# Gate and down projection with tokens as the stationary operand, a choice of the expert in five steps, and weight copies in other places of five hand-written queues

## Chip, cores and metric

One Trainium2 chip, all 8 NeuronCores. Each core runs the same program on two of the 16 sequences, without exchange between cores. The metric is the device time of the slowest core in microseconds (us). A core has five engines with queues of their own: TensorE (PE; its weight loads are listed as PEld), VectorE (DVE), ScalarE (ACT), GpSimd (POOL) and SyncE (SP), which issues the DMAs.

## What is computed

```python
x = x + tanh(g_xattn) * attention(layernorm(x), ctx, mask)
x = x + tanh(g_ffn) * ffn(layernorm(x))

def attention(x, context, mask):           # x, context: 16 x 256 x 256; 16 heads of 64
    q, k, v = heads(x @ Wq), heads(context @ Wk), heads(context @ Wv)
    sim = where(mask, q @ k.T / 8, -max)   # then
    attn = softmax(clip(sim, -5, 5))
    return (attn @ v) @ Wo + bo

def ffn(x):                                # 8 experts, LoRA of rank 4 on one shared pair wi, wo
    top1 = argmax(x @ gate_W.T + gate_b)
    base = x @ wi_W.T + wi_b               # 256 -> 1024
    # for the expert i = top1 of each token:
    return relu(base + (x @ lora_A[i].T) @ lora_B[i].T) @ wo_W.T + wo_b
```

All of it is float32. The kernel gets that precision out of TensorE's faster fp32r matmuls by writing each operand as a sum: hi, the operand rounded to fp32r, and lo, the rest. A product is then three matmuls: hi x hi, hi x lo, lo x hi.

## The kernel before

A core handles its two sequences as batches 0 and 1. Every piece of work is a step with a name, a batch and an index, as `scores 1.4`; five strings (TENSOR_ORDER, SCALAR_ORDER, VECTOR_ORDER, GPSIMD_ORDER, SYNC_ORDER) give each engine's steps in the order in which its queue runs them, and semaphores join them. An engine waits at the head of its queue, so everything behind a waiting step waits too. Batch 1's first steps are mixed in with batch 0's later ones.

The steps, with the lines that the profile shows:

- Weights: SP loads a piece (`w:`), one engine rounds it to hi (`hi:`, L513), one subtracts to get lo (`lo:`, L464 on GpSimd, L793 on VectorE). wq and wk have four pieces, wv, wo, wi, wf and lora two, gate one. wi and wf reuse the load buffers of wq and wk. The buffers of inter lie over load buffers too, so `up` on VectorE also waits for lo of wf.
- Activations: `x_stats`, `x_rstd`, `x_norm` normalise; `xT` turns x on TensorE (L608), ScalarE takes hi out of PSUM (L513) and VectorE lo (L793). `ctx` splits the context, which arrives turned.
- `q`, `k` (four groups of four heads) and `v` (four pieces): twelve or six matmuls on TensorE (L678, L693, L707) into one of two PSUM banks g_ps, which are used in turn; hi and lo are taken out by ScalarE and VectorE, and the lo frees the bank.
- `scores` (L641) of a pair of heads goes into s_ps; `clip` (VectorE, L903) masks and clips; `probs` on ScalarE takes the exponential twice (L528 to hi, L529 in full), `probs` on GpSimd the lo (L489); `apply` (L661) multiplies with v, and its third product needs that lo. `den` (ScalarE, L535 and L536) copies the denominators, `norm` (VectorE, L823 to L831) inverts them and scales; `o` splits the result of two pairs (L513, L470). `apply` of pair k waits for `norm` of pair k - 2.
- `wo` (L722) projects, `x2` (L951) adds the residual, `x2_stats`, `x2_rstd`, `x2_norm` normalise, `x2T` turns.
- `gateT` (L736): gate_w (40 columns: 8 gate logits and 32 down-projection columns of LoRA) is the stationary operand and the 256 tokens move, so the result is 40 x 256. ScalarE copies it to SBUF and `gate` (L743) turns it back with an identity matmul in float32, tokens on partitions. `choose` (VectorE, L838 to L864) finds the first greatest logit of each token in eight steps and leaves only the chosen expert's four down-projection values, split, in down_s. `downT` (L749) turns them.
- `up` (L764, four groups), `add_lora` (L772) adds the chosen expert's part and the bias to the same bank, ReLU and split (L513, L966), `y` (L784) projects down and is added to the residual (L973), `store` writes it out.

A `fill` is two idle matmuls that keep TensorE busy before x has arrived.

## Time and profile before

| | us |
|---|---|
| median of 3 runs | 134.35 |
| lowest, highest | 133.76, 135.5 |
| the profiled execution | 134.26 |
| its span, slowest core | 132.5 |
| spans of the 8 cores | 131.8 to 132.5 |
| busy: PE, PEld, DVE, ACT, POOL | 123.5, 114.0, 96.1, 85.0, 78.6 |

The span runs from the first to the last instruction of a core; 1.76 us of the execution's time lie around it. Matmuls are pipelined and each is shown with a length of some 0.28 us although the next starts earlier, so the distance between two starts tells what a matmul costs. "Idle before" is the time in which the engine had nothing running, with what ended it. Granted TensorE clock: 1.0 (2.4 GHz) throughout.

### The profile page before, as it was taken

What the parts mean: (1) busy time and instruction counts of PE and PEld (TensorE: products, weight loads), DVE (VectorE), ACT (ScalarE), POOL (GpSimd) and SP (SyncE); (2) the same over time, 40 slices, a digit from 0 to 9 for tenths busy, and PEclk for the clock granted to TensorE, in tenths of its full rate; (3) what the DMA queues carried; (4) which work ended last, traced back from release to release, by engine and by line L of the source; (5) the groups of instructions that cost most, each with busy time, mean ns of one, the idle gap of its engine ahead of it and who ended that gap; (6) DMA issues with size and microseconds to landing.
All of it is one profiled execution on the core that took longest, in us unless ns stands there. A gap on an engine that the chain in (4) does not pass through costs nothing.

```text
span 132.5 us, 2659 instructions; the slowest of 8 cores (131.8 to 132.5 us)
## 1 busy us (share of the span) xinstructions
PE 123.5 (93%) x1002; PEld 114.0 (86%) x1002; DVE 96.1 (73%) x208; ACT 85.0 (64%) x135; POOL 78.6 (59%) x65
## 2 busy tenths in 40 slices
...
GB/s 116 149 323 317 265 283 229 0 158 186 248 49 2 0 5 0 0 0 148 95 0 48 36 0 2 0 0 5 2 0 0 0 5 0 40 40 5 0 40 40
DMA packets 4332, 9.39 MB, mean 71 GB/s; under 512 B 608, under 2 KB 1120, under 8 KB 4320
## 3 DMA queue, kind: packets, MB, share of 16 engines
...
q14 instruction: 4, 0.03, 0.1%
...
## 4 chain that ended last, share of the span: by engine, by line
PE 49%; ACT 15%; DVE 15%; POOL 7%; issue 6%; DMA 5%; SPq 1%; ACTq 0%; DVEq 0%; POOLq 0%
PE g_ps L678 7%; PE g_ps L784 7%; PE o_ps L661 6%; POOL probs_lo_part L489 5%; PE g_ps L707 5%; PE g_ps L693 5%; PE s_ps L641 5%; DMA x_in<-in_x 5%; PE s_ps L764 4%; PE g_ps L722 4%; ACT probs_hi_part L528 4%; ACT exp_s L529 4%; PE s_ps L722 4%; DVE o_raw L827 2%; DVE den_T L823 2%
## 5 line engine op out<-in xcount | busy, mean ns | idle before, releaser
L489 POOL TENSOR_TENSOR probs_lo_part<-exp_s,probs_hi_part 128x1024 fp32r<-128x1024 f32 x16 | 38.5, 2407 | 13.3 <-ACT exp_s L529 13.2
L903 DVE SCALAR_TENSOR_TENSOR exp_s<-s_ps,bound 128x1024 f32<-128x1024 f32 x16 | 19.5, 1217 | 1.0 <-PE o_ps L661 0.7
L528 ACT ACTIVATE probs_hi_part<-exp_s 128x1024 fp32r<-128x1024 f32 x16 | 16.9, 1053 | 1.5 <-DVE exp_s L903 1.4
L529 ACT ACTIVATE exp_s<-exp_s 128x1024 f32<-128x1024 f32 x16 | 16.7, 1046 | 0.0
L661 PE MATMUL o_ps<-probs_lo_part,v_hi 128*128 128x256 f32 x64 | 10.6, 289 | 0.5 <-POOL probs_lo_part L489 0.4
L470 POOL TENSOR_TENSOR oT_lo<-o_raw,oT_hi 128x512 fp32r<-128x512 f32 x8 | 10.4, 1303 | 0.9 <-ACT oT_hi L513 0.9
L661 PE MATMUL o_ps<-probs_hi_part,v_hi 128*128 128x256 f32 x64 | 10.7, 289 | 0.0
L661 PE MATMUL o_ps<-probs_hi_part,v_lo 128*128 128x256 f32 x64 | 10.2, 282 | 0.0
L661 PEld LDWEIGHTS o_ps<-probs_lo_part,v_hi 128*128 128x128 f32 x64 | 8.7, 191 | 1.1 <-POOL probs_lo_part L489 1.0
L661 PEld LDWEIGHTS o_ps<-probs_hi_part,v_hi 128*128 128x128 f32 x64 | 8.7, 188 | 0.6
L661 PEld LDWEIGHTS o_ps<-probs_hi_part,v_lo 128*128 128x128 f32 x64 | 8.8, 190 | 0.0
L535 ACT ACTIVATE o_raw<-o_ps 64x256 f32<-64x256 f32 x16 | 6.1, 382 | 3.3 <-PE o_ps L661 3.0
L513 ACT ACTIVATE oT_hi<-o_raw 128x512 fp32r<-128x512 f32 x8 | 5.0, 628 | 5.0 <-DVE o_raw L831 5.0
L784 PE MATMUL g_ps<-wf_hi,inter_hi 128*128 128x256 f32 x32 | 8.0, 287 | 0.1
L513 ACT ACTIVATE xT_hi<-g_ps 128x512 fp32r<-128x512 f32 x3 | 1.8, 594 | 9.7 <-PE g_ps L608 9.7
L797 DVE BATCH_NORM_STATS2 stats<-x_in 128x6 f32<-128x256 f32 x6 | 2.4, 418 | 7.7 <-DMA x_in<-in_x 7.7
L784 PE MATMUL g_ps<-wf_lo,inter_hi 128*128 128x256 f32 x32 | 7.8, 283 | 0.0
L641 PE MATMUL s_ps<-qT_hi,kT_hi 64*128 64x256 f32 x64 | 7.8, 311 | 0.0
L823 DVE STREAM_TRANSPOSE den_T<-o_raw 128x256 f32<-128x256 f32 x16 | 7.0, 437 | 1.0 <-ACT o_raw L536 0.9
L457 POOL TENSOR_TENSOR rstd<-var_eps,neg_half 128x2 f32<-128x2 f32 x4 | 2.8, 697 | 8.1 <-DVE var_eps L806 8.1
L464 POOL TENSOR_TENSOR wq_lo<-w_buf,wq_hi 128x512 fp32r<-128x512 f32 x2 | 3.0, 1524 | 7.6 <-ACT wq_hi L513 7.6
L827 DVE STREAM_TRANSPOSE o_raw<-den_inv 128x256 f32<-128x256 f32 x16 | 7.1, 446 | 0.5
...
## 6 DMA issues: line engine op xcount, KB each, us to landing
...
```

Source lines behind the costliest of these rows:

```text
L470: pool.tensor_tensor(oT[1][:, 2 * k:2 * k + 2, :], o_raw[:, s:s + 2, :], as_f32(oT[0][:, 2 * k:2 * k + 2, :]), ALU.subtract).then_inc(o_lo, 1)
L489: pool.tensor_tensor(lo, exp_s[:, k % 2, heads, :, :], as_f32(hi), ALU.subtract) \
L528: act.activation(probs[0][:, k % 2, :, :, :], c, ACT.Exp, scale=SCALE).then_inc(exp_hi, 1)
L529: act.activation(c, c, ACT.Exp, scale=SCALE).then_inc(exp_done, 1)
L641: last = pe.matmul(s_ps[a][:, h, j, :], kT[kp][rows, slot, a, keys], qT[qp][rows, slot, a, :], start=j == 0 and n == 0, stop=j == JC - 1 a ...
L661: last = pe.matmul(o_ps[k % 2][:, h, :], v[vp][:, j, k, h:h + 2, :].rearrange("k a d -> k (a d)"), probs[pp][:, k % 2, h, j, :], start=n = ...
L678: last = pe.matmul(ps[:, T * a:T * a + T], wq[wp][:, c, cols], xT[xp][:, c, :], start=n == a == c == 0, stop=n == 2 and a == 1 and c == KC ...
L722: last = pe.matmul(ps[:, 0:D], oT[op][:, c, 128 * k:128 * k + 128], wo[wp][:, c, :], start=n == c == wp == 0, stop=n == 1 and c == NP - 1)
L784: last = pe.matmul(ps[:, 0:D], inter[ip][:, f, 128 * k:128 * k + 128], wf[wp][:, f, :], start=n == f == wp == 0, stop=n == 1 and f == FC - 1)
L823: dve.transpose(den_T[:, :], o_raw[:, slot, :]).then_inc(den_turned, 1)
L827: dve.transpose(o_raw[:, slot, :].rearrange("p (a b) -> p a b", b=32), den_inv[:, :, None].to_broadcast([128, T // 32, 32])).then_inc(inv_ ...
L903: last = dve.scalar_tensor_tensor(exp_s[:, k % 2, :, :, :].rearrange("p h j t -> p (h j) t"), s_ps[k % 2][:, :, :, :].rearrange("p h j t - ...
```

## The change

Three things are changed. First, the gate and down projection: the turned tokens (128 at a time) become the stationary operand and gate_w's 40 columns move, so that the result has tokens on partitions at once. `gateT`, ScalarE's copy of it and the identity matmuls of `gate` go; `gate` is now twelve small matmuls. Second, `choose` has five waits instead of eight: comparing and ranking are one instruction for each half of the tokens, and the product with the chosen expert is formed straight from the ranks, once into down_s and once into the unsplit buffer. Third, the five orders. The copies of weights stand elsewhere and partly on other engines (lo of wq 0.1, wk 0.3 and gate go from VectorE to GpSimd, lo of wq 0.3 the other way, hi of gate from ScalarE to VectorE), the loads are issued in another order, some steps of the main work change places, and there are two fills instead of three. Semaphores of q_lo, k_lo, v_lo and o_lo are now one for each index; what they stand for is the same, and `apply` waits for two of v_lo by name where it waited for a count. Lines of the orders are shown where they matter to the text.

```diff
 TENSOR_ORDER = (
...
-    "apply 1.3, x2T 0.0, v 1.3, gateT 0.0, scores 1.6, gate 0.0, scores 1.7, apply 1.4, downT 0.0, up 0.0, "
...
-    "add_lora 0.3, wo 1.0, wo 1.1, y 0.0, x2T 1.0, y 0.1, gateT 1.0, up 1.0, gate 1.0, up 1.1, up 1.2, "
...
+    "xT 1.0, apply 0.2, k 1.0, q 1.0, apply 0.3, v 1.0, q 1.1, scores 0.6, scores 0.7, apply 0.4, apply 0.5, "
...
+    "k 1.1, scores 1.0, scores 1.1, v 1.1, apply 0.6, q 1.2, apply 0.7, v 1.2, scores 1.2, scores 1.3, k 1.2, "
...
+    "v 1.3, gate 0.0, scores 1.6, scores 1.7, apply 1.4, downT 0.0, up 0.0, apply 1.5, add_lora 0.0, up 0.1, "
...
+    "x2T 1.0, y 0.1, gate 1.0, up 1.0, up 1.1, up 1.2, downT 1.0, up 1.3, add_lora 1.0, add_lora 1.1, "
...
-    "hi:lora 0.0, den 0.6, hi:wi 0.1, probs 1.0, q 1.2, v 1.2, den 0.7, probs 1.1, k 1.2, o 0.2, o 0.3, k 1.3, "
...
-    "v 1.3, gateT 0.0, o 1.1, probs 1.5, den 1.4, downT 0.0, probs 1.6, den 1.5, up 0.0, probs 1.7, up 0.1, "
-    "den 1.6, den 1.7, up 0.2, o 1.2, up 0.3, o 1.3, x2T 1.0, gateT 1.0, downT 1.0, up 1.0, up 1.1, up 1.2, "
...
+    "hi:wk 0.0, ctx 0.0, hi:wk 0.1, k 0.0, hi:wq 0.0, xT 0.0, hi:wv 0.0, k 0.1, tanh 0.0, hi:wq 0.1, q 0.0, "
...
+    "probs 1.0, v 1.2, probs 1.1, hi:wi 0.0, k 1.2, den 0.7, k 1.3, o 0.2, o 0.3, q 1.3, den 1.0, probs 1.2, "
+    "den 1.1, probs 1.3, o 1.0, den 1.2, hi:wi 0.1, probs 1.4, x2T 0.0, v 1.3, den 1.3, o 1.1, probs 1.5, "
+    "den 1.4, downT 0.0, probs 1.6, den 1.5, up 0.0, probs 1.7, den 1.6, up 0.1, o 1.2, hi:wf 0.1, den 1.7, "
+    "up 0.2, o 1.3, up 0.3, x2T 1.0, downT 1.0, up 1.0, up 1.1, up 1.2, up 1.3")
...
-    "q 0.3, norm 0.1, xT 1.0, clip 0.4, k 1.0, q 1.0, biases 0.0, clip 0.5, norm 0.2, norm 0.3, v 1.0, clip 0.6, "
...
-    "v 1.2, norm 0.6, norm 0.7, k 1.2, clip 1.2, k 1.3, q 1.3, clip 1.3, norm 1.0, x2 0.0, norm 1.1, "
...
-    "choose 0.0, clip 1.6, norm 1.4, clip 1.7, up 0.0, norm 1.5, up 0.1, norm 1.6, norm 1.7, up 0.2, x2 1.0, "
...
+    "bounds 0.0, v 0.0, clip 0.0, v 0.1, lo:wv 0.1, q 0.1, x_stats 1.0, clip 0.1, v 0.2, x_stats 1.1, q 0.2, "
...
+    "xT 1.0, norm 0.1, clip 0.4, k 1.0, biases 0.0, q 1.0, clip 0.5, norm 0.2, norm 0.3, v 1.0, clip 0.6, q 1.1, "
...
+    "norm 0.6, k 1.2, norm 0.7, k 1.3, clip 1.2, q 1.3, clip 1.3, norm 1.0, norm 1.1, x2 0.0, x2 0.1, "
...
+    "choose 0.0, clip 1.6, norm 1.4, clip 1.7, up 0.0, norm 1.5, norm 1.6, up 0.1, norm 1.7, x2 1.0, "
+    "x2_stats 1.0, up 0.2, x2 1.1, x2_stats 1.1, up 0.3, x2_norm 1.0, y 0.0, x2T 1.0, y 0.1, choose 1.0, up 1.0, "
...
 GPSIMD_ORDER = (
-    "lo:wk 0.0, ctx 0.0, x_rstd 0.0, lo:wq 0.2, ones 0.0, probs 0.0, lo:wk 0.2, lo:wq 0.3, x_rstd 1.0, "
-    "probs 0.1, probs 0.2, lo:wo 0.1, ctx 1.0, probs 0.3, o 0.0, probs 0.4, probs 0.5, lo:wf 0.0, o 0.1, "
-    "probs 0.6, probs 0.7, probs 1.0, lo:wi 0.0, o 0.2, probs 1.1, residual 0.0, o 0.3, probs 1.2, probs 1.3, "
-    "x2_rstd 0.0, o 1.0, x2_bias 0.0, lo:wi 0.1, probs 1.4, probs 1.5, probs 1.6, o 1.1, probs 1.7, lo:wf 0.1, "
-    "o 1.2, o 1.3, residual 1.0, x2_rstd 1.0, x2_bias 1.0")
+    "lo:wk 0.0, ctx 0.0, x_rstd 0.0, lo:wq 0.1, ones 0.0, lo:wq 0.2, probs 0.0, lo:wk 0.2, x_rstd 1.0, "
+    "probs 0.1, lo:wk 0.3, lo:gate 0.0, probs 0.2, ctx 1.0, lo:wo 0.1, probs 0.3, o 0.0, probs 0.4, probs 0.5, "
+    "lo:wf 0.0, o 0.1, probs 0.6, probs 0.7, probs 1.0, probs 1.1, residual 0.0, o 0.2, lo:wi 0.0, o 0.3, "
+    "probs 1.2, probs 1.3, x2_rstd 0.0, x2_bias 0.0, o 1.0, probs 1.4, lo:wi 0.1, probs 1.5, o 1.1, probs 1.6, "
+    "probs 1.7, o 1.2, residual 1.0, o 1.3, lo:wf 0.1, x2_rstd 1.0, x2_bias 1.0")
...
 SYNC_ORDER = (
-    "w:wk 0.0, ctx 0.0, x 0.0, w:wq 0.0, w:wk 0.1, w:wv 0.0, w:wq 0.1, w:wq 0.2, smalls 0.0, w:wv 0.1, x 1.0, "
-    "w:wk 0.2, w:wk 0.3, w:wq 0.3, w:gate 0.0, w:wo 0.0, w:wo 0.1, ctx 1.0, w:wi 0.0, w:wi 0.1, w:wf 0.0, "
-    "lora 0.0, lora 0.1, residual 0.0, w:wf 0.1, residual 1.0, store 0.0, store 0.1, store 1.0, store 1.1")
+    "w:wk 0.0, ctx 0.0, x 0.0, w:wk 0.1, w:wq 0.0, w:wv 0.0, smalls 0.0, w:wq 0.1, w:gate 0.0, w:wq 0.2, "
+    "w:wv 0.1, w:wk 0.2, w:wo 0.0, w:wk 0.3, x 1.0, w:wo 0.1, lora 0.0, w:wq 0.3, ctx 1.0, w:wi 0.0, lora 0.1, "
+    "w:wf 0.0, residual 0.0, w:wi 0.1, residual 1.0, w:wf 0.1, store 0.0, store 0.1, store 1.0, store 1.1")
...
+        def events(name, n):
+
+            sems = [ctx.enter_context(nc.semaphore(f"{name}{i}")) for i in range(n)]
+            return sems
...
+            if isinstance(sem, list):
+                at = b * len(sem) + k
+                if at >= 0:
+                    eng.wait_ge(sem[at % len(sem)], at // len(sem) + 1)
+                return
...
-                                       as_f32(oT[0][:, 2 * k:2 * k + 2, :]), ALU.subtract).then_inc(o_lo, 1)
+                                       as_f32(oT[0][:, 2 * k:2 * k + 2, :]), ALU.subtract).then_inc(o_lo[k], 1)
+                elif what.startswith("hi:"):
+                    name = what[3:]
+                    _, _, buf, w = PIECES[name][k]
+                    wait_piece(pool, name, k)
+                    pool.tensor_copy(w[0], buf).then_inc(rounded[name][k], 1)
...
-                elif what == "gateT":
-                    wait(act, gateT_mm, b)
-                    evac(gateT[b], src[0:GA, 0:T], gateT_ready)
...
                         if vp == LO:
-                            wait(pe, v_lo, b, 1 + 2 * (k // (NP // 2)))
+                            for j in range(JC):
+                                wait(pe, v_lo, b, j + 2 * (k // (NP // 2)))
...
-                elif what == "gateT":
+                elif what == "gate":
 
                     wait(pe, x2T_hi, b)
                     wait_split(pe, "gate", [0])
-                    for n, (wp, xp) in enumerate(DATA_LATE):
+                    for n, (xp, wp) in enumerate([(HI, HI), (HI, LO), (LO, HI)]):
                         if xp == LO:
                             wait(pe, x2T_lo, b)
-                        for c in range(KC):
-                            last = pe.matmul(ps[0:GA, 0:T], gate_w[wp][:, c, :], x2T[b][xp][:, c, :],
-                                             start=n == c == 0, stop=n == 2 and c == KC - 1)
-                    last.then_inc(gateT_mm, 1)
-                elif what == "gate":
-
-                    wait(pe, gateT_ready, b)
-                    for i in range(IT):
-                        last = pe.matmul(ps[:, 64 * i:64 * i + GA], gateT[b][:, 128 * i:128 * i + 128],
-                                         ident[0:GA, 0:GA], start=True, stop=True)
+                        for i in range(IT):
+                            for c in range(KC):
+                                last = pe.matmul(ps[:, 64 * i:64 * i + GA],
+                                                 x2T[b][xp][:, c, 128 * i:128 * i + 128], gate_w[wp][:, c, :],
+                                                 start=n == i == c == 0, stop=n == 2 and i == IT - 1 and c == KC - 1)
                     last.then_inc(gate_mm, 1)
...
-                dve.tensor_tensor(ranked[:, :, :], logits[:, :, :], top[:, :, None].to_broadcast([128, IT, E]),
-                                  ALU.is_equal).then_inc(pick, 1)
+
+                for i in range(IT):
+                    last = dve.scalar_tensor_tensor(ranked[:, i, :], logits[:, i, :], top[:, i:i + 1], rank[:, i, :],
+                                                    ALU.is_equal, ALU.mult)
+                last.then_inc(pick, 1)
                 wait(dve, pick, b, 2)
-                dve.tensor_tensor(ranked[:, :, :], ranked[:, :, :], rank[:, :, :], ALU.mult).then_inc(pick, 1)
+                dve.tensor_reduce(first[:, :], ranked[:, :, :], AX.X, ALU.max).then_inc(pick, 1)
                 wait(dve, pick, b, 3)
-                dve.tensor_reduce(first[:, :], ranked[:, :, :], AX.X, ALU.max).then_inc(pick, 1)
-                wait(dve, pick, b, 4)
-                dve.tensor_tensor(chosen[:, :, :], ranked[:, :, :], first[:, :, None].to_broadcast([128, IT, E]),
-                                  ALU.is_equal).then_inc(pick, 1)
-                wait(dve, pick, b, 5)
-                for i in range(IT):
-                    last = dve.tensor_tensor(down[b][:, i, :].rearrange("p (e r) -> p e r", r=R),
-                                             g[:, i, E:GA].rearrange("p (e r) -> p e r", r=R),
-                                             chosen[:, i, :, None].to_broadcast([128, E, R]), ALU.mult)
-                last.then_inc(pick, 1)
-                wait(dve, pick, b, 6)
 
                 wait(dve, downT_mm, b, -1)
                 if b == 0:
                     dve.wait_ge(ones_set, 1)
+
+                def chosen(out_, i):
+
+                    return dve.scalar_tensor_tensor(
+                        out_.rearrange("p (e r) -> p e r", r=R),
+                        ranked[:, i, :, None].to_broadcast([128, E, R]), first[:, i:i + 1],
+                        g[:, i, E:GA].rearrange("p (e r) -> p e r", r=R), ALU.is_equal, ALU.mult)
+
+                for i in range(IT):
+                    chosen(down_s[:, i, 0:ER], i)
+                for i in range(IT):
+                    last = chosen(down[b][:, i, :], i)
+                last.then_inc(pick, 1)
+                wait(dve, pick, b, 4)
                 dve.tensor_copy(down_s[:, :, 2 * ER:3 * ER], down[b][:, :, :])
-                dve.tensor_copy(down_s[:, :, 0:ER], down[b][:, :, :]).then_inc(pick, 1)
-                wait(dve, pick, b, 7)
                 sub(down_s[:, :, ER:2 * ER], down[b][:, :, :], down_s[:, :, 0:ER], down_ready)
...
+                elif what.startswith("hi:"):
+                    name = what[3:]
+                    _, _, buf, w = PIECES[name][k]
+                    wait_piece(dve, name, k)
+                    dve.tensor_copy(w[0], buf).then_inc(rounded[name][k], 1)
```

## Rows read from the trace of the kernel before

**Rows 1.** The profile's page: busy share of each engine; GB/s moved in 40 slices.

```profile
PE 123.5 (93%) x1002; PEld 114.0 (86%) x1002; DVE 96.1 (73%) x208; ACT 85.0 (64%) x135; POOL 78.6 (59%) x65
...
GB/s 116 149 323 317 265 283 229 0 158 186 248 49 2 0 5 0 0 0 148 95 0 48 36 0 2 0 0 5 2 0 0 0 5 0 40 40 5 0 40 40
```

**Rows 2.** The chain of waits: start us, duration us, what (line, instructions).

```profile
1.64 6.00 DMA x_in<-in_x
...
34.40 1.63 PE s_ps L641 x24
```

**Rows 3.** Timeline of TensorE's matmuls: start, us, line, tiles, count [idle, releaser].

```profile
39.05 0.74 PE L693 MATMUL g_ps<-cT_lo,wk_hi 128*128 128x256 f32 x4
39.80 0.74 PE L678 MATMUL g_ps<-xT_hi,wq_hi 128*128 128x256 f32 x4
...
67.77 0.73 PE L678 MATMUL g_ps<-xT_hi,wq_hi 128*128 128x256 f32 x4 [0.68 <-DVE kT_lo L793]
...
83.88 0.43 PE L736 MATMUL g_ps<-x2T_hi,gate_w_hi 128*40 128x256 f32 x2 [0.57 <-DVE x2T_lo L793]
...
89.81 0.41 PE L749 MATMUL g_ps<-ident,down_s 128*128 128x128 f32 x2 [1.17 <-DVE down_s L793]
...
99.39 0.74 PE L661 MATMUL o_ps<-probs_lo_part,v_hi 128*128 128x256 f32 x4 [0.36 <-POOL probs_lo_part L489]
...
103.81 0.39 PE L722 MATMUL s_ps<-wo_hi,oT_hi 128*128 128x256 f32 x1 [0.36 <-ACT oT_hi L513]
```

**Rows 4.** The same view, batch 1's gate projection and its neighbours.

```profile
115.25 0.40 PE L736 MATMUL g_ps<-xT_hi,gate_w_hi 128*40 128x256 f32 x2
...
115.96 0.63 PE L764 MATMUL s_ps<-xT_hi,wi_hi 128*128 128x256 f32 x4
...
117.45 0.64 PE L743 MATMUL g_ps<-ident,c_in 40*128 40x40 f32 x4
118.02 0.74 PE L764 MATMUL s_ps<-xT_hi,wi_hi 128*128 128x256 f32 x4
```

**Rows 5.** Groups by shape: line engine op tiles shapes count | busy, mean ns.

```profile
L743 PEld LDWEIGHTS g_ps<-ident,c_in 40*128 40x128 f32 x4 | 0.5, 186 | 0.1
...
L736 PEld LDWEIGHTS g_ps<-x2T_hi,gate_w_lo 128*40 128x40 f32 x2 | 0.2, 114 | 0.0
```

**Rows 6.** Timeline of VectorE: batch 1's choice of the expert.

```profile
118.12 0.17 DVE L838 TENSOR_TENSOR logits<-g_ps,rows_in 128x16 f32<-128x16 f32 x1 [2.19 <-PE g_ps L743]
...
119.36 0.29 DVE L854 TENSOR_TENSOR c_in<-g_ps,chosen 128x32 f32<-128x32 f32 x2
...
120.02 0.23 DVE L793 TENSOR_TENSOR down_s<-c_in,down_s 128x64 fp32r<-128x64 f32 x1
```

**Rows 7.** Timeline of GpSimd.

```profile
32.99 2.40 POOL L489 TENSOR_TENSOR probs_lo_part<-exp_s,probs_hi_part 128x1024 fp32r<-128x1024 f32 x1 [2.84 <-ACT exp_s L529]
...
37.70 1.29 POOL L474 TENSOR_TENSOR cT_lo<-c_in,cT_hi 128x512 fp32r<-128x512 f32 x1
...
90.21 2.41 POOL L489 TENSOR_TENSOR probs_lo_part<-exp_s,probs_hi_part 128x1024 fp32r<-128x1024 f32 x1 [3.23 <-ACT exp_s L529]
93.31 2.41 POOL L489 TENSOR_TENSOR probs_lo_part<-exp_s,probs_hi_part 128x1024 fp32r<-128x1024 f32 x1 [0.68 <-ACT exp_s L529]
...
103.90 1.30 POOL L470 TENSOR_TENSOR oT_lo<-o_raw,oT_hi 128x512 fp32r<-128x512 f32 x1 [0.38 <-ACT oT_hi L513]
```

**Rows 8.** Timeline of VectorE around the named steps.

```profile
64.94 0.45 DVE L823 STREAM_TRANSPOSE den_T<-o_raw 128x256 f32<-128x256 f32 x1
...
67.03 0.69 DVE L793 TENSOR_TENSOR kT_lo<-g_ps,kT_hi 128x512 fp32r<-128x512 f32 x1
...
78.99 1.23 DVE L903 SCALAR_TENSOR_TENSOR exp_s<-s_ps,bound 128x1024 f32<-128x1024 f32 x1 [0.36 <-PE s_ps L641]
...
108.67 0.48 DVE L951 SCALAR_TENSOR_TENSOR x_in<-s_ps,tgate,x_in 128x256 f32<-128x256 f32 x1 [0.88 <-PE s_ps L722]
```

**Rows 9.** Timeline of ScalarE, the step den 0.7.

```profile
62.13 0.38 ACT L535 ACTIVATE o_raw<-o_ps 64x256 f32<-64x256 f32 x1
```

More of the change, by code:

```diff
@@ L172, in gated_cross_attention_and_lora_ffn @@
         x2T = [pair_of("x2T", [128, KC, T]), xT]
-        gateT = [t[0:GA, 0, 0:T] for t in x2n]
         down = [t[:, 1, 0:IT * ER].rearrange("p (i n) -> p i n", i=IT) for t in x2n]
@@ L213, in gated_cross_attention_and_lora_ffn @@
         x2T_mm = event("x2T_mm", 1)
-        gateT_mm = event("gateT_mm", 1)
         gate_mm = event("gate_mm", 1)
@@ L240, in gated_cross_attention_and_lora_ffn @@
         xT_lo = event("xT_lo", 1)
-        v_lo = event("v_lo", 4)
+        v_lo = events("v_lo", 4)
         clipped = event("clipped", NP)
@@ L252, in gated_cross_attention_and_lora_ffn @@
         x2T_lo = event("x2T_lo", 1)
-        pick = event("pick", 8)
+        pick = event("pick", 5)
         down_ready = event("down_ready", 1)
@@ L292, in as_f32 @@
             return ap.bitcast(F32)
-        FREES = {"q": q_lo, "k": k_lo, "v": v_lo, "xT": xT_lo, "wo": x2_ready, "x2T": x2T_lo, "gateT": gateT_ready,
-                 "gate": down_ready, "downT": downT_ready, "up": inter_lo, "y": y_ready, "scores": clipped}
+        FREES = {"q": q_lo, "k": k_lo, "v": v_lo, "xT": xT_lo, "wo": x2_ready, "x2T": x2T_lo, "gate": down_ready, "downT": downT_ready, "up": inter_lo, "y": y_ready, "scores": clipped}
         def late_bank(what, b, k):
@@ L884, in _ @@
                         sub(w[1], buf, w[0], split[name][k])
+                elif what.startswith("hi:"):
[3 more added lines that the diff above has]
+                    dve.tensor_copy(w[0], buf).then_inc(rounded[name][k], 1)
+                elif what == "o":
+                    wait(dve, wo_mm, b, -1)
+                    wait(dve, o_hi, b, k)
+                    s = 2 * (k % 2)
+                    sub(oT[1][:, 2 * k:2 * k + 2, :], o_raw[:, s:s + 2, :], oT[0][:, 2 * k:2 * k + 2, :], o_lo[k])
                 elif what == "biases":
@@ L934, in _ @@
                     sub(v[1][:, j, cols, 0:3:2, :], src.rearrange("p (a b d) -> p a b d", b=2, d=DH),
-                        v[0][:, j, cols, 0:3:2, :], v_lo)
+                        v[0][:, j, cols, 0:3:2, :], v_lo[k])
                 elif what == "q":
                     wait(dve, q_hi, b, k)
-                    sub(qT[1][:, k % 2, :, :], two, qT[0][:, k % 2, :, :], q_lo)
+                    sub(qT[1][:, k % 2, :, :], two, qT[0][:, k % 2, :, :], q_lo[k])
                 elif what == "k":
                     wait(dve, k_hi, b, k)
-                    sub(kT[1][:, k % 2, :, :], two, kT[0][:, k % 2, :, :], k_lo)
+                    sub(kT[1][:, k % 2, :, :], two, kT[0][:, k % 2, :, :], k_lo[k])
                 elif what == "xT":
```

8 lines of the change are left out of this document (3 added, 5 removed), and 33 rows, old and new, of tables (SCALAR_ORDER, TENSOR_ORDER, VECTOR_ORDER).

## Prediction

> **What bounds the kernel now.** I read the busy shares first: TensorE's matmuls fill 93% of the span [rows 1], more than any other engine by 20 points. So the question is where TensorE stops, and I read its own timeline next, looking only for places where the start of one group lies later than the group before it explains (four 256-column matmuls need 0.47 us, twelve 1.40). There are nine such places worth over 0.15 us, most of them in [rows 3]. Until 10.6 us the kernel waits for x: its transfer alone takes 6.00 us from 1.64 [rows 2], and statistics and normalising follow. The stalls after that: 0.45 us around 39 (a matmul group that would start at 38.88 starts at 39.05, the next at 39.80 instead of 39.52), 0.83 at 67.77, 0.73 at 83.88, 1.32 at 89.81, 0.28 near 92.7, 0.51 at 99.39, 0.6 to 0.75 at 103.81 and just after it, 0.58 near 111.9 and 0.24 before the last output. The sum is some 5.7 us. The printed idle times are smaller because the modelled end of a matmul lies up to 0.16 us behind the moment at which the next could start. This sum is the most that any reordering could win; all other time is matmuls, or bubbles of about 0.1 us where the kind of matmul changes.
>
> **The gate projection (TensorE).** Removed in each batch: six matmuls of 256 columns with a 40-column stationary operand, 0.71 us (115.25 to 115.96), and two float32 matmuls that turn the result, 0.57 us and 0.1 us more in the group behind them (117.45 to 118.02) [rows 4]. With the bubble ahead of them that is 1.47 us in batch 1; in batch 0, where it stands between the scores, I count 1.33 us the same way. Added: twelve matmuls of 40 columns, each with a 128-column stationary operand of its own. No row has exactly this. The nearest are the removed turning matmuls: 40 columns move, 128 are loaded, the load takes 186 ns [rows 5], and four issue in (0.64 - 0.28) / 3 = 0.12 us each [rows 4]. The low bound is 0.07 us, the spacing of the scores' matmuls, which load 128 columns too, but in alternating halves of the rows (24 in 1.63 us) [rows 2]. The high bound is a load that is not overlapped at all and a matmul that waits out its length: 0.28 us. I take 0.12, since those rows share both widths: 12 x 0.12 = 1.44 us. Net: +0.1 us in batch 0, 0 in batch 1. The bounds make it -0.6 to +2.0 us a batch.
> The loads' durations tell that the stationary operand's columns are what is paid: 114 ns with 40 of them, 186 with 128 [rows 5], 0.82 ns a column. The Trainium skill (TensorE: Matmul & The Clock Gate, section LDWEIGHTS) says the same and speaks against this change: a load takes its columns divided by 1.2, whatever the rows, so an estimate from that page is 107 ns for each new load where 33 ns were needed; its sum would be 1.28 us for the twelve instead of my 1.44. The slope of the trace agrees with it.
>
> ScalarE loses the copy of the turned gates in both batches (0.38 us each). In batch 0 it lies in ScalarE's idle time ahead of o 1.1, and in batch 1 behind up 1.0 on TensorE: worth nothing. One fill (two matmuls) less lies ahead of the arrival of x: nothing either.
>
> **The choice of the expert (VectorE).** Before, it takes 118.12 to 120.25 = 2.13 us, eleven instructions in eight dependent steps; a dependent step costs 0.207 us (six from 118.12 to 119.36), a second independent instruction 0.12 [rows 6]. After, it is again eleven instructions, in five waits: sum, maximum (2 x 0.21), two compare-and-multiply (0.12 + 0.21), maximum 0.21, four products (3 x 0.12 + 0.21), copy and difference 0.34 together: 1.87 us. Saved: 0.25 us. In batch 0 it is on the path: down_s is what TensorE waits for at 89.81 [rows 3]. In batch 1 downT stands three up-groups later and the saving is covered. If the fused form costs 0.1 us more an instruction, the saving is gone and 0.3 lost; if nothing extra is paid for the independent ones, 0.6 is saved.
>
> **The order of the queues.** Weight copies are only moved. GpSimd gains wq 0.1 and wk 0.3 (1.3 to 1.5 us each) and the small gate difference, and gives up wq 0.3; VectorE gives up wq 0.1, wk 0.3 and gains wq 0.3. I follow each stall.
> (a) Near 39 TensorE's k 1.0 waits for GpSimd's ctx 1.0, which ran from 37.70 behind the 2.4 us of wo 0.1 [rows 7]. Now ctx 1.0 comes ahead of wo 0.1. What was put ahead instead (wk 0.3 and gate, 1.6 us) fits in the 2.84 us in which GpSimd waited at 32.99 [rows 7]. ctx_lo is there at about 36.4. VectorE now does xT 1.0 ahead of norm 0.1, so q 1.0 doesn't wait either. Gain 0.45.
> (b) At 67.77 TensorE's q 1.3 waits for its bank, which kT_lo of k 1.2 frees; VectorE gets to it only at 67.03, behind norm 0.7 (64.94 to 67.03) [rows 8]. Now k 1.2 comes ahead of norm 0.7: free at about 65.4 on the new clock, gain 0.83. The next late thing is norm 0.7 itself: its copy den 0.7 is moved on ScalarE from 62.13 [rows 9] to behind probs 1.1, wi 0.0 and k 1.2, to about 65. norm 0.7 then ends near 67.6, when apply 1.1 wants it; a loss of 0 to 0.5 us, taken as 0.
> (c) From 75 to 90 VectorE is packed: clip 1.4 begins at 78.99 after 0.36 us of idling [rows 8]. Followed from 67.6 with the same durations, VectorE is free for it at 77.5 and TensorE delivers the scores at 77.4. So (a) and (b) pass through, and the 0.25 us of the choice and about 0.1 of that slack are added, against +0.1 for the gate.
> (d) Near 99 the last apply waits for GpSimd. o 1.1 (1.3 us) now stands ahead of probs 1.6 instead of behind it and uses the 0.68 us of waiting at 93.31, and wi 0.1 (2.4 us) falls into the 3.23 us ahead of 90.21 [rows 7]. The last difference comes 0.68 us earlier against its forerunner, the one before 0.6 us later: stall 0.51 gone, 0.3 new. Gain 0.2.
> (e) wf 0.1 becomes GpSimd's last big piece, behind o 1.3. Behind it VectorE's up 0.2 waits, and behind up 0.2 stand x2 1.1 (next batch's norm) and TensorE's y 0.0 (bank). Take T as the start of o 1.3 on GpSimd, 103.90 [rows 7]: o 1.3 1.3, wf 2.4, up 0.2 0.7 = T + 4.4 (108.3); x2 1.1 started at 108.67 [rows 8] and y 0.0 at 108.46. It fits with 0.15 to 0.35 us to spare, so 0, with a loss of up to 0.3. On ScalarE the first copy of wf 0.1 (1.05 us) now stands ahead of den 1.7, which it lets through at about 98.5, when the last apply is done (98.4): 0 to 0.3 as well.
> (f) SP: wo 0.0, wk 0.2 and wk 0.3 are issued ahead of x 1.0, which lands some 3.4 us later (1 MB at about 300 GB/s [rows 1]), near 20; its statistics stand ahead of clip 0.1 on VectorE, at 22.3: covered. If it landed after 24, scores and exponentials of batch 0 would slip one for one. wi 0.1 now waits behind the residual (about 60 us), wanted at 77; wf 0.1 issues at 67, wanted at 97. Covered. tanh stands on ScalarE ahead of q 0.0 at 13.5; the row of small inputs is two transfers further forward, due by 12.
>
> Sum: 0.45 + 0.83 + 0.25 + 0.1 - 0.1 + 0.2 = 1.73 us. The profiled execution took 134.26, its span 132.5 and 1.76 around it; 134.26 is 0.1 below the median of the three runs, which is nothing beside their spread. 134.26 - 1.73 = 132.5 us, -1.3%, less than the 2% at which a measurement of this kernel can be told from no change.
>
> **Rivals.**
> A, the forecast, small gain: 132.5, own range 131.7 to 133.6. Chance 0.58.
> B, more is won: the small matmuls issue at the scores' 0.07 (-0.6 us in batch 1, partly hidden in batch 0), the stall before x2T 1.0 shrinks, and norm 1.3 and o 1.1 come earlier. For it speaks that some 4 us of stalls are still in my path after the change; a quarter of them gone as well gives 134.26 - 1.73 - 0.6 - 1.0 = 130.9. Against it: VectorE is packed there. Chance 0.24.
> C, the stalls only move. The order trades one tight wait for another: den 0.7 behind wi 0.0 (b), wf 0.1 in front of x2 1.1 (e), and the choice remains the last to come. With (b) giving back 0.5, (e) 0.3 and (d) nothing, the gain is 0.7: 133.6, up to 134.2. Chance 0.12.
> D, slower: the narrow matmuls can't hide their loads. One needs the 186 ns load and then its own run, 0.28 us each. 24 of them cost 6.7 us in place of 2.9 for both batches; 1 us of batch 0's share falls into the wait for down_s that stands there anyway (the choice starts when VectorE is through with norm 1.3), so +2.8 us: 134.26 - 1.73 + 2.8 = 135.3, +0.8%. It decides from 0.12 + 2.7 / 24 = 0.23 us a matmul on. For it: 40 columns leave little time to hide a load. Against: the turning matmuls did it at 0.12 [rows 4]. Chance 0.06. Anything over 136.9 (+2%) would need a late x as well.
>
> **How the numbers follow.** Predicted is A's 132.5. A and C with most of B reach from 130.9 to 134.3. Faster by over 2% means below 131.6: B and the low edge of A, 0.25. Slower by over 2%: 0.03. Within 2%: the rest, 0.72.
>
> **What would show it.** Right: no wait of q 1.3 at about 66 and none of k 1.0 near 38; wo 0.0 starts near 69.0 instead of 70.71 and downT 0.0 near 88.2; from the first logits to down_s 1.87 us; twelve small matmuls in 1.4 us; the last output transfer 1.7 us earlier. Wrong: small matmuls at over 0.2 us; a wait of apply 1.1 or wo for VectorE near 68; a wait of up 0.2 for wf_lo that delays x2 1.1 or y 0.0; clip 0.1 behind the load of x.

## The result and the profile after

The changed kernel takes 133.66 us (median of 20 runs), the kernel before, run beside it, 135.24: ratio 0.9888, 95% interval 0.9858 to 0.9919. It is 1.1% faster, less than the 2% that count as a difference; the prediction had 1.3%. The kernel before was itself 0.9 us slower here than in the three runs that the prediction started from, so its 132.5 us is to be held against 134.26 x 0.9888 = 132.8 us. The profiled execution took 134.72 us.

The page of after, its busy shares and GB/s in 40 slices (answers [rows 1]); TensorE has as many matmul records as before, VectorE one instruction less:

```profile
PE 122.7 (92%) x1002; PEld 113.9 (86%) x1002; DVE 96.2 (72%) x207; ACT 84.2 (63%) x132; POOL 81.5 (61%) x67
...
GB/s 105 193 292 308 324 306 220 7 0 0 9 353 41 2 5 0 0 0 5 219 20 237 5 0 0 0 0 5 2 0 0 0 5 0 39 39 5 0 39 39
```

The page is of the slowest core, 6, which got one weight piece late: its TensorE stood idle for 2.33 us ahead of q 0.0, and xT 0.0 to apply 0.0 took 16.53 us there. All rows of after below are of core 4, with a span of 130.6 us, which is typical of the eight. Since x arrives at another moment in every execution, I compare stretches between landmarks on TensorE, in us. Each landmark is the median of its time on the eight cores of one profile, and a stretch is the difference of two such medians; the last column is of the last kernel under Experiments:

| stretch | before | after | last kernel |
|---|---|---|---|
| xT 0.0 to apply 0.0 | 13.49 | 14.10 | 13.37 |
| apply 0.0 to wo 0.0 | 46.74 | 45.50 | 45.48 |
| wo 0.0 to x2T 0.0 | 10.57 | 10.41 | 10.40 |
| x2T 0.0 to downT 0.0 | 8.52 | 8.47 | 7.09 |
| downT 0.0 to y 0.0 | 18.68 | 18.51 | 19.57 |
| y 0.0 to the last matmul's end | 21.27 | 21.13 | 21.12 |
| apply 0.0 to the last matmul's end | 105.78 | 104.02 | 103.66 |

"The end" below is the last line. Taken core by core, the lines behind apply 0.0 are the same within 0.03 us; the first is 13.39, 13.94 and 13.36. Behind apply 0.0 the change wins 1.76 us, and ahead of it it loses 0.61 (0.55 core by core). TensorE's timeline of after (start, us; in brackets idle time and releaser) shows where:

```profile
22.39 0.74 PE L685 MATMUL g_ps<-xT_hi,wq_hi 128*128 128x256 f32 x4 [0.31 <-DVE qT_lo L795]
...
36.73 0.71 PE L668 MATMUL o_ps<-probs_hi_part,v_hi 128*128 128x256 f32 x4 [0.17 <-issue]
...
66.57 0.63 PE L685 MATMUL g_ps<-xT_hi,wq_hi 128*128 128x256 f32 x4
...
82.30 0.62 PE L744 MATMUL g_ps<-gate_w_hi,x2T_hi 128*128 128x40 f32 x4 [0.47 <-DVE x2T_lo L795]
...
88.31 0.41 PE L751 MATMUL g_ps<-ident,down_s 128*128 128x128 f32 x2 [1.26 <-DVE down_s L795]
...
99.14 0.62 PE L766 MATMUL g_ps<-x2T_hi,wi_hi 128*128 128x256 f32 x3 [0.42 <-DVE inter_lo L983]
...
103.95 0.28 PE L729 MATMUL s_ps<-wo_hi,oT_hi 128*128 128x256 f32 x1
```

Against [rows 3]: q 1.3 (66.57) no longer waits, nor do the groups near 39 or wo (103.95). The waits for x2T_lo and down_s are much as they were (0.47 for 0.57, 1.26 for 1.17). Three stalls are new: q 0.2 at 22.39, apply 0.2 at 36.73 and up 0.3 at 99.14; measured from start to start they are 0.48, 0.36 and 0.58 us. The first begins on VectorE:

```profile
15.26 2.56 DVE L911 TENSOR_SCALAR bound<-rows_in 128x4 f32<-128x4 uint8 x2
16.19 1.63 DVE L795 TENSOR_TENSOR v_lo<-g_ps,v_hi 128x512 fp32r<-128x512 f32 x1
17.86 1.23 DVE L920 SCALAR_TENSOR_TENSOR exp_s<-s_ps,bound 128x1024 f32<-128x1024 f32 x1
```

and beside it GpSimd:

```profile
15.83 0.12 POOL L489 MEMSET down_s<- 128x4 f32 x1
15.87 0.15 POOL L490 MEMSET down_s<- 128x60 f32 x1
15.95 0.96 POOL L491 MEMSET v_hi<- 128x1024 f32 x1
16.84 0.96 POOL L492 MEMSET v_lo<- 128x1024 f32 x1
```

Two tiny instructions on 128x4 elements, `bounds 0.0`, take 2.56 us and end with GpSimd's memsets (17.80). In the kernel before they took 0.24.

The gate projection of batch 1 (answers [rows 4]) and its choice (answers [rows 6]):

```profile
113.61 0.52 PE L744 MATMUL g_ps<-gate_w_hi,xT_hi 128*128 128x40 f32 x4
113.98 0.60 PE L744 MATMUL g_ps<-gate_w_lo,xT_hi 128*128 128x40 f32 x4
114.42 0.60 PE L744 MATMUL g_ps<-gate_w_hi,xT_lo 128*128 128x40 f32 x4
114.87 0.36 PE L766 MATMUL s_ps<-xT_hi,wi_hi 128*128 128x256 f32 x1
```

```profile
115.06 0.17 DVE L840 TENSOR_TENSOR logits<-g_ps,rows_in 128x16 f32<-128x16 f32 x1 [0.76 <-PE g_ps L744]
115.27 0.17 DVE L843 TENSOR_REDUCE top<-logits 128x2 f32<-128x16 f32 x1
115.47 0.37 DVE L847 SCALAR_TENSOR_TENSOR ranked<-logits,top,rank 128x8 f32<-128x8 f32 x2
115.87 0.17 DVE L851 TENSOR_REDUCE first<-ranked 128x2 f32<-128x16 f32 x1
116.08 0.41 DVE L860 SCALAR_TENSOR_TENSOR down_s<-ranked,first,g_ps 128x32 fp32r<-128x32 f32 x2
116.40 0.40 DVE L860 SCALAR_TENSOR_TENSOR c_in<-ranked,first,g_ps 128x32 f32<-128x32 f32 x2
116.83 0.19 DVE L871 CAST down_s<-c_in 128x64 fp32r<-128x64 f32 x1
116.94 0.22 DVE L795 TENSOR_TENSOR down_s<-c_in,down_s 128x64 fp32r<-128x64 f32 x1
```

Twelve small matmuls take 114.87 - 113.61 = 1.26 us, 0.105 each. The choice takes 2.10 us (115.06 to 117.16), where it was 2.13. In batch 0, where TensorE waits for it, it takes 2.20 us (85.97 to 88.17) and took 2.12.

### The profile page after: what moved, and what is told of

The parts are those of the page before. It is cut to its first block, busy times and chain, and to the rows that moved or that the text cites. A ratio compares the mean times of both kernels' runs of the same rounds, so it can differ in the third digit from the quotient of the medians.

```text
span 132.9 us, 2671 instructions; the slowest of 8 cores (129.9 to 132.9 us)
## 1 busy us (share of the span) xinstructions
PE 122.7 (92%) x1002; PEld 113.9 (86%) x1002; DVE 96.2 (72%) x207; ACT 84.2 (63%) x132; POOL 81.5 (61%) x67
## 4 chain that ended last, share of the span: by engine, by line
PE 48%; DVE 17%; POOL 11%; DMA 8%; ACT 6%; issue 6%; SPq 2%; DVEq 0%; POOLq 0%
PE o_ps L668 10%; DMA w_buf<-in_Wv 8%; PE g_ps L786 7%; PE g_ps L685 5%; POOL probs_lo_part L498 5%; PE s_ps L647 5%; PE s_ps L729 4%; PE g_ps L714 4%; PE s_ps L766 4%; PE g_ps L700 4%; DVE exp_s L920 3%; POOL oT_lo L474 2%; DVE bound L911 2%; POOL wi_lo L468 2%; ACT probs_hi_part L537 2%
## 5 line engine op out<-in xcount | busy, mean ns | idle before, releaser
L498 POOL TENSOR_TENSOR probs_lo_part<-exp_s,probs_hi_part 128x1024 fp32r<-128x1024 f32 x16 | 39.3, 2456 | 10.9 <-ACT exp_s L538 10.8
L468 POOL TENSOR_TENSOR wq_lo<-w_buf,wq_hi 128x512 fp32r<-128x512 f32 x2 | 3.6, 1798 | 7.0 <-ACT wq_hi L522 7.0
L685 PE MATMUL g_ps<-xT_hi,wq_hi 128*128 128x256 f32 x32 | 5.4, 290 | 2.6 <-DVE xT_lo L795 2.3
L685 PEld LDWEIGHTS g_ps<-xT_hi,wq_hi 128*128 128x128 f32 x32 | 4.4, 188 | 3.7 <-DVE xT_lo L795 2.5
```

Source lines behind the costliest of these rows:

```text
L468: pool.tensor_tensor(w[1], buf, as_f32(w[0]), ALU.subtract).then_inc(split[name][k], 1)
L498: pool.tensor_tensor(lo, exp_s[:, k % 2, heads, :, :], as_f32(hi), ALU.subtract) \
L685: last = pe.matmul(ps[:, T * a:T * a + T], wq[wp][:, c, cols], xT[xp][:, c, :], start=n == a == c == 0, stop=n == 2 and a == 1 and c == KC ...
```

## Experiments

Each kernel ran beside the kernel before, its ratio is to that, with its 95% interval. Below some 0.5% the ratio tells nothing, and the traces' landmarks decide.

**The new computations alone, on the old orders.** The kernel before with the gate projection of after (twelve small matmuls, and no copy on ScalarE):

```diff
-x2T 0.0, v 1.3, gateT 0.0, scores 1.6, gate 0.0, scores 1.7
+x2T 0.0, v 1.3, gate 0.0, scores 1.6, scores 1.7
```

> The kernel before with the new gate projection alone: twelve small matmuls, no copy by ScalarE, the orders otherwise as before. In the trace of the changed kernel twelve of them take 1.26 us where the old way took 1.47 in batch 1. Theory (the orders carry the gain): 0.1 to 0.4 us less than the kernel before, ratio 0.997 to 0.999. Rival (dropping the copy and the second visit to TensorE is what shortened the path to the choice of the expert): over 0.8 us less, ratio below 0.994, and downT 0.0 over 0.5 us earlier after the first transpose of x.

Ratio 1.0022 (0.9976 to 1.0067), end 105.90. From y 0.0 to the end it is 0.14 us faster (21.13), in batch 0 it loses 0.16 from x2T 0.0 to downT 0.0: worth nothing, and not the 0.1 to 0.4 us that I expected.

The kernel before with the choice in five steps:

```diff
-    dve.tensor_tensor(ranked, logits, top, is_equal)
-    dve.tensor_tensor(ranked, ranked, rank, mult)
+    dve.scalar_tensor_tensor(ranked[i], logits[i], top[i], rank[i], is_equal, mult)
```

> The kernel before with the choice of the expert in five steps alone. Theory (a fused instruction costs 0.2 us and the independent ones don't overlap as copies do): from the first logits to down_s 2.1 to 2.2 us as in the changed kernel, against 2.12 before; time the same, ratio 0.999 to 1.001. My forecast's own term: 1.87 us and 0.25 us less, ratio 0.998, with downT 0.0 0.25 us earlier.

Ratio 0.9988 (0.9946 to 1.0029), end 105.78, as before; the choice takes 2.10 us. The steps are fewer but the instructions aren't, and each fused one takes 0.2 us.

**The orders alone.** The changed kernel with the old projection and choice put back:

```diff
-x2T 0.0, v 1.3, gate 0.0, scores 1.6, scores 1.7
+x2T 0.0, v 1.3, gateT 0.0, scores 1.6, gate 0.0, scores 1.7
 SCALAR_ORDER
+v 1.3, gateT 0.0, den 1.3
```

> The changed kernel with the old gate projection (features stationary, then turned) and the old choice in eight steps put back: the orders of the queues are all that is left of the change. Theory: since each of the two new computations alone was worth nothing on the old orders, all of the gain is the orders': 104.0 to 104.3 us from apply 0.0 to the end, ratio 0.988 to 0.991. Rival: on the new order the shorter choice or the missing turn matters, since the wait ahead of downT 0.0 and the wait ahead of gate 0.0 stand on the path: 0.4 to 0.7 us of the gain are missing, ratio 0.993.

Ratio 0.9945 (0.991 to 0.9979), end 104.75, with 8.97 us from x2T 0.0 to downT 0.0: what the rival named. VectorE's timeline of this run, core 0, shows norm 1.3 waiting for ScalarE:

```profile
84.42 0.45 DVE L837 STREAM_TRANSPOSE den_T<-o_raw 128x256 f32<-128x256 f32 x1 [0.47 <-ACT o_raw L549]
```

and ScalarE has the turned gates' copy just ahead of den 1.3:

```profile
83.22 0.38 ACT L526 ACTIVATE x2n<-g_ps 40x256 f32<-40x256 f32 x1 [0.77 <-PE g_ps L750]
83.62 0.38 ACT L548 ACTIVATE o_raw<-o_ps 64x256 f32<-64x256 f32 x1
```

So the copy went behind den 1.3:

```diff
-v 1.3, gateT 0.0, den 1.3
+v 1.3, den 1.3, gateT 0.0
```

> The orders-only kernel of the run before, with ScalarE's copy of the turned gates (gateT 0.0) behind den 1.3 instead of ahead of it. In that run norm 1.3 on VectorE waited 0.47 us for den 1.3, and the way from x2T 0.0 to downT 0.0 was 8.97 us instead of 8.47. Theory: it was the place of that copy alone; with it moved the way is 8.5 us and the end comes 104.2 us after apply 0.0, so that the orders hold all of the gain and the two new computations none. Rival: the two computations are worth something on the new orders whatever the place of the copy: 8.7 us or more, and 104.5 to 104.7 to the end.

Ratio 0.9879 (0.9829 to 0.9929), end 104.18, x2T 0.0 to downT 0.0 8.58. Behind apply 0.0 the orders hold 1.60 of the 1.76 us; the two new computations are worth the other 0.16.

**Single terms of the sum, on the old orders.** Step (b):

```diff
-norm 0.6, norm 0.7, k 1.2
+norm 0.6, k 1.2, norm 0.7
```

> The kernel before, with one entry moved: VectorE does k 1.2 ahead of norm 0.7. Theory (step b of the prediction, the largest term): TensorE's wait of 0.83 us for q 1.3's bank goes, wo 0.0 starts 0.8 us earlier after apply 0.0 (46.0 instead of 46.8), and the end comes 0.7 to 0.83 us earlier: from apply 0.0 to the last matmul's end 105.0 instead of 105.8, ratio 0.994. Rival: it is given back, because VectorE is full up to the choice of batch 0 and norm 0.7 comes later by what k 1.2 takes: wo 0.0 is earlier, but downT 0.0 waits longer and the end comes less than 0.3 us earlier, ratio 0.998 to 1.0.

Ratio 1.0023 (0.9982 to 1.0063), end 106.13: no gain, as the rival had it, but by another way, since x2T 0.0 to downT 0.0 is as before (8.52). TensorE's timeline, core 0, shows q 1.3 (66.23) without a wait, then a new one at apply 1.1, for GpSimd, which has the low parts of wi 0.0 and o 0.2 ahead of that of probs 1.1, and one at x2T 0.0:

```profile
66.23 0.63 PE L678 MATMUL g_ps<-xT_hi,wq_hi 128*128 128x256 f32 x4
...
69.03 0.74 PE L661 MATMUL o_ps<-probs_lo_part,v_hi 128*128 128x256 f32 x4 [0.29 <-POOL probs_lo_part L489]
...
80.90 0.63 PE L608 MATMUL g_ps<-ident,x2n 128*128 128x128 f32 x4 [0.72 <-DVE x2n L811]
```

The second is VectorE's x2_norm 0.0, 1.45 us for the two, beside GpSimd's o 1.0:

```profile
79.31 1.45 DVE L811 TENSOR_SCALAR x2n<-x,moments,rstd 128x256 f32<-128x256 f32 x2
```

```profile
78.98 1.30 POOL L470 TENSOR_TENSOR oT_lo<-o_raw,oT_hi 128x512 fp32r<-128x512 f32 x1
```

In after it takes 0.73, since GpSimd waits for x2n itself, with x2_bias 0.0 ahead of o 1.0. That one entry, added:

```diff
-x2_rstd 0.0, o 1.0, x2_bias 0.0
+x2_rstd 0.0, x2_bias 0.0, o 1.0
```

> The kernel before with k 1.2 ahead of norm 0.7 (as in the run that gained nothing) and one entry more: GpSimd does x2_bias 0.0 ahead of o 1.0, as the changed kernel does, so that it stands idle while VectorE normalises x2. Theory: the gain at q 1.3 was given back because VectorE's x2_norm took 1.45 us beside GpSimd's o 1.0 instead of 0.73 with GpSimd idle; now it takes 0.75, x2T 0.0 starts 10.6 us after wo 0.0 instead of 11.29, and the end comes 105.4 us after apply 0.0 instead of 106.1. Rival: VectorE is simply full up to the choice, x2T 0.0 is earlier, but gate 0.0 or downT 0.0 wait for it, and the end stays at 106.0.

Ratio 0.9956 (0.9911 to 1.0), end 105.47 (105.38 core by core), wo 0.0 to x2T 0.0 10.57: what was given back there is kept, and x2_norm 0.0 takes 0.73 us again (core 0):

```profile
80.43 0.73 DVE L811 TENSOR_SCALAR x2n<-x,moments,rstd 128x256 f32<-128x256 f32 x2
```

The stall at apply 1.1 stays, and 0.3 to 0.4 of the 0.83 us arrives.

Step (a):

```diff
-lo:wo 0.1, ctx 1.0
+ctx 1.0, lo:wo 0.1
-norm 0.1, xT 1.0
+xT 1.0, norm 0.1
```

> The kernel before, with two entries moved: GpSimd does ctx 1.0 ahead of the low part of wo 0.1, and VectorE does xT 1.0 ahead of norm 0.1. Theory (step a): the two stalls near 39 go, 0.45 us, and all after it is 0.3 to 0.45 us earlier: 105.3 to 105.5 from apply 0.0 to the end. Rival, from the trace of the changed kernel: apply 0.2 must wait for what norm 0.0 and the exponentials' low parts leave (0.36 us there), and the net gain is 0.1 us or less. Neither can be told in the timed ratio (0.997 against 0.999), only in the trace.

Ratio 0.9998 (0.9959 to 1.0037), end 105.96. The stalls near 39 are gone, and later ones stand in for them: 0.30 us ahead of v 1.0 (42.04, core 0), 0.19 at 48.39 and 0.29 at 58.58; q 1.3 still waits 0.85. The rival holds, and the end is 0.18 us later than before.

**The new stalls of after.** GpSimd's constants:

```diff
-lo:wq 0.1, ones 0.0, lo:wq 0.2
+lo:wq 0.1, lo:wq 0.2, ones 0.0
```

> The changed kernel with GpSimd's ones 0.0 back behind wq 0.2, so that its fills no longer run beside VectorE's bounds 0.0 (0.23 us before, 2.56 us after). Theory (the two engines shut each other out there, VectorE loses 2.3 us and with it clip 0.0, q_lo 0.1 and TensorE's q 0.2): bounds back at 0.23 us, the 0.48 us that q 0.2 waits for its bank gone, and 0.3 to 0.5 us less than the changed kernel. Rival (VectorE catches up behind it, or the next wait, of apply 0.2 for norm 0.0 or of downT 0.0 for the choice, takes it): bounds short, but the time equal within 0.1 us.

Ratio 0.9885 (0.9839 to 0.9931). Bounds 0.0 takes 0.72 us (core 4), not the expected 0.23, as its first instruction still lies beside the end of wq 0.1 on GpSimd; q 0.2's wait is gone. xT 0.0 to apply 0.0 is 13.49 again, the end 104.06. The cores at full clock have a mean span of 130.2 us over all runs, where after has 130.6.

The order of the first loads and copies, as near as possible to that before:

```diff
 SYNC_ORDER
-w:wk 0.1, w:wq 0.0
+w:wq 0.0, w:wk 0.1
 SCALAR_ORDER
-hi:wk 0.1, k 0.0, hi:wq 0.0
+hi:wq 0.0, hi:wk 0.1, k 0.0
```

> The changed kernel with the load and the first copy of wq 0.0 ahead of those of wk 0.1 again, as before. In the profile of the changed kernel one core of eight had its wq 0.0 only at 12.4 us, and since that copy stands ahead of xT on ScalarE, TensorE stood still for 2.33 us more; the other seven had it by 9.4. Theory (the new load order makes the slowest core slower): spans of the typical core unchanged at 130.5, no core late by over 2 us for it, and the slowest core 0.3 to 1 us shorter. Rival (that core's DMAs were late for another reason, in whatever order): no difference.

Ratio 0.9938 (0.9897 to 0.998), neither expectation: the mean span of the cores at full clock is 131.1 us instead of 130.6. K 0.1 starts 0.60 to 1.58 us behind xT 0.0 on the eight cores instead of 0.60 on all, and xT 0.0 to apply 0.0 takes 14.67. So this part of the new order isn't to blame for what after loses there; it wins some 0.5 us. Whether by the loads or by ScalarE's copies was not separated.

Up 0.3's stall, with GpSimd's constants moved as above:

```diff
-norm 1.6, up 0.1
+up 0.1, norm 1.6
```

> The changed kernel with the constants of GpSimd behind the low part of wq 0.2 (as in the run before) and VectorE's up 0.1 ahead of norm 1.6. Theory: the new stall of 0.58 us at up 0.3 is VectorE's order, since inter_lo of up 0.1 frees the bank of up 0.3; it goes, wo 1.0 starts 0.5 us earlier and the end comes at 103.5 us from apply 0.0 instead of 104.06; ratio to the kernel before 0.985. Rival: norm 1.6, later by the 0.7 us of up 0.1, makes o 1.3 on GpSimd late, and wo 1.1 or x2 1.0 waits for it: the stall moves and the end stays within 0.15 us of 104.06.

Ratio 0.9882 (0.9839 to 0.9926), end 104.32. It is the rival: up 0.3 no longer waits, and wo 1.0 waits instead, for the high part of o that follows norm 1.7 (core 4; 0.79 us from start to start):

```profile
101.98 0.39 PE L729 MATMUL s_ps<-wo_hi,oT_hi 128*128 128x256 f32 x1 [0.63 <-ACT oT_hi L522]
```

**The largest stall, at downT 0.0.** Norm 1.3 (2.06 us) stands ahead of the choice on VectorE and is wanted later than it:

```diff
 VECTOR_ORDER
-v 1.3, norm 1.3, choose 0.0
+v 1.3, choose 0.0, norm 1.3
 SCALAR_ORDER
-o 1.1, probs 1.5, den 1.4, downT 0.0
+probs 1.5, den 1.4, downT 0.0, o 1.1
```

> The changed kernel with the constants of GpSimd moved (as above), and in batch 0 VectorE chooses the expert ahead of norm 1.3, while ScalarE does probs 1.5, den 1.4 and downT 0.0 ahead of o 1.1. Theory: what TensorE waits for at downT 0.0 (1.41 us) is not the choice's own length but norm 1.3, 2.06 us, ahead of it on VectorE; with the choice first the wait is 0.1 us, norm 1.3 is used only later, and the end comes 103.0 us after apply 0.0 instead of 104.06, ratio to the kernel before 0.981. Rival: the exponentials' chain (clip, ScalarE, GpSimd's low parts) sets the pace behind it; the stall turns up again at the low part of apply 1.5 or at apply 1.6, and the end is within 0.3 us of 104.06, ratio 0.988.

Ratio 1.0181 (1.0107 to 1.0256): neither expectation. The end comes 107.7 us after apply 0.0 on five cores, 3.7 us lost where 1 was to be won (the expectation of the next run says 3), and 108.4 on the three whose granted clock fell meanwhile. VectorE's timeline, core 0:

```profile
83.38 0.17 DVE L843 TENSOR_REDUCE top<-logits 128x2 f32<-128x16 f32 x1
83.59 4.73 DVE L847 SCALAR_TENSOR_TENSOR ranked<-logits,top,rank 128x8 f32<-128x8 f32 x2
88.36 0.17 DVE L851 TENSOR_REDUCE first<-ranked 128x2 f32<-128x16 f32 x1
```

and GpSimd's:

```profile
83.57 2.42 POOL L468 TENSOR_TENSOR wi_lo<-w_buf,wi_hi 128x1024 fp32r<-128x1024 f32 x1
85.93 2.37 POOL L498 TENSOR_TENSOR probs_lo_part<-exp_s,probs_hi_part 128x1024 fp32r<-128x1024 f32 x1
```

Taken one at a time, the two are these:

```profile
83.59 2.43 DVE L847 SCALAR_TENSOR_TENSOR ranked<-logits,top,rank 128x8 f32<-128x8 f32 x1
```

```profile
85.94 2.38 DVE L847 SCALAR_TENSOR_TENSOR ranked<-logits,top,rank 128x8 f32<-128x8 f32 x1
```

Each of the two instructions on 8 elements a partition waits for one of GpSimd, until 86.0 and until 88.30. The last kernel has the constants moved and the choice first as this one, and clears GpSimd from beside the choice:

```diff
 GPSIMD_ORDER
-lo:wi 0.1, probs 1.5, o 1.1, probs 1.6
+probs 1.5, lo:wi 0.1, probs 1.6, o 1.1
 SCALAR_ORDER
-v 1.3, den 1.3, probs 1.5
+v 1.3, den 1.3, hi:wf 0.1, probs 1.5
```

> The run before (choice ahead of norm 1.3) lost 3 us instead of winning 1: the two first fused instructions of the choice took 4.73 us, from 83.59 to the end of GpSimd's low parts of wi 0.1 and of probs 1.5 at 88.30. This kernel keeps the choice first and takes GpSimd's work away from beside it: GpSimd does the low part of wi 0.1 behind probs 1.5 and o 1.1 behind probs 1.6, and ScalarE splits wf 0.1 ahead of probs 1.5, so that GpSimd gets probs 1.5 at about 85.8, when the choice is done. Theory: VectorE's instructions with all operands in SBUF wait for GpSimd, and nothing else was wrong; the fused pair takes 0.46 us, the choice 2.1 us, the wait ahead of downT 0.0 0.1 to 0.4 us, and the end comes 103.2 to 104.0 us after apply 0.0 (part of the gain is lost because GpSimd's low parts of probs 1.6 and 1.7 become what TensorE waits for), ratio 0.982 to 0.988. Rival: the fused form is slow by itself in this place (its operand comes from PSUM, where TensorE is writing the scores): the pair takes over 2 us again, and the end stays over 106.

Core 3, VectorE and TensorE:

```profile
83.54 0.36 DVE L847 SCALAR_TENSOR_TENSOR ranked<-logits,top,rank 128x8 f32<-128x8 f32 x2
...
85.01 0.22 DVE L795 TENSOR_TENSOR down_s<-x2n,down_s 128x64 fp32r<-128x64 f32 x1
```

```profile
86.14 0.38 PE L751 MATMUL g_ps<-ident,down_s 128*128 128x128 f32 x2
...
93.02 0.74 PE L668 MATMUL o_ps<-probs_lo_part,v_hi 128*128 128x256 f32 x4 [0.82 <-POOL probs_lo_part L498]
...
96.63 0.62 PE L668 MATMUL o_ps<-probs_lo_part,v_hi 128*128 128x256 f32 x3 [0.51 <-POOL probs_lo_part L498]
```

The pair takes 0.36 us and downT 0.0 waits for nothing. TensorE writes the scores meanwhile (82.99 to 84.6) as it did in the run before, so the rival, a fused form that is slow in this place by itself, is refuted. From x2T 0.0 to downT 0.0 1.38 us are won; 1.06 are given back up to y 0.0, at the low parts of apply 1.6 and 1.7 (0.98 and 0.67 us from start to start), where GpSimd is now the last to come. The end is 103.66, as expected. It took 132.0 us against 133.85 of the kernel before beside it, ratio 0.9892 (0.985 to 0.9934), where 0.982 to 0.988 was expected. That ratio can't be told from the changed kernel's; the spans of its cores at full clock can: 129.5 us on average against 131.7 of the kernel before beside it (2.2 less), where the change alone had 130.6 and the kernel before 132.0 in the sessions next to it (1.3 less).

## Why the prediction was right, point by point

The size came out (1.1% for 1.3%). Behind apply 0.0 the stretches give 1.24 + 0.16 + 0.05 + 0.17 + 0.14 = 1.76 us, where the sum had 1.73 for all; ahead of it 0.6 were lost, where the sum had nothing. Several steps missed, and the sum held because errors of both signs met: that it came so near is luck.

The two absolute landmarks are no proof. DownT 0.0 was to start near 88.2 and does so at 88.19 (median), but x came 0.4 us earlier in this execution (xT 0.0 at 9.7 instead of 10.1), and 0.6 us were then lost ahead of apply 0.0. Against apply 0.0 it is 1.47 us earlier, where 1.53 were forecast. "Near 69.0" for wo 0.0 doesn't follow from the prediction's own terms: 70.71 - 0.45 - 0.83 = 69.43.

- (a) and (b), 1.28 us up to wo 0.0: 1.24 measured, and norm 0.7 ended at 67.53 as reckoned (67.6). Two things were not seen. Behind xT 1.0 apply 0.2 now starts 0.36 us late, when norm 0.0 on VectorE is through (36.63; the row names no releaser), and some 0.3 us less at other changes between groups made up for it. And the terms don't stand by themselves: each alone on the old orders won nothing, since a stall removed at one place came up at the next queue. For (b), x2_bias 0.0 ahead of o 1.0 was shown to be one needed part; that wi 0.0 and o 0.2 behind probs 1.1 are the other is argued from the row at 69.03 and wasn't tried. For (a), no companion was looked for.
- (c), the choice: forecast 2.13 to 1.87, and 0.25 us net with the slack and the gate; measured 2.10 in batch 1, 2.20 instead of 2.12 in batch 0, where it counts, and 0.05 us in that stretch. The 0.16 us between wo 0.0 and x2T 0.0 may be the slack of 0.1; no run separates it. The mis-sized term is the fused instruction: independent ones come every 0.16 to 0.2 us (115.47 x2 0.37), not 0.12, and in batch 0 the comparisons are held for 0.1 us by GpSimd besides.
- The gate projection: forecast 0.12 us a matmul, 1.44 for twelve, measured 0.105 and 1.26. The estimate from the Trainium skill (TensorE: Matmul & The Clock Gate, section LDWEIGHTS), 107 ns a load and 1.28 us, was nearer than mine from the turning matmuls. It still wins 0.14 us in batch 1, and on the old orders it lost 0.16 in batch 0. Rival D is refuted: 0.28 us a matmul was never near. ScalarE's missing copy was costed at nothing because it lies in idle time; that is true of its old place, but behind v 1.3 on the new order the same 0.38 us cost 0.5.
- (d): 0.2 forecast, 0.17 measured from downT 0.0 to y 0.0, but by another way, so this agreement is luck too. The new stall of 0.3 at apply 1.6 is there (0.33), and the last apply's fell to 0.2. Not seen were two larger ones: the two groups of wo take 5.92 us instead of 6.61, and up 0.3 waits 0.58 us: VectorE does norm 1.6 ahead of up 0.1, whose low part frees up 0.3's bank. The run that undid it showed that this is no loss: VectorE is full, and one of the two must wait.
- (e) as forecast, no loss: y 0.0 waits for nothing, before and after, and x2T 1.0 for 0.39 us instead of 0.42.
- (f), the start: "covered" was right of the loads and wrong of the copies. I counted what GpSimd gains (wq 0.1) in microseconds of GpSimd, not what stands beside it on VectorE: 0.61 us, all of it back when the constants moved (13.37 us in the last kernel).

Rival A happened. B's 1 us more is there to be won, but not by itself: the last kernel has 0.4 us more behind apply 0.0, and 0.7 ahead of it (0.6 core by core). C's stalls that only move are what each single edit showed.
